# First pass of an attention and FFN layer: two stages per tile made into one pipeline of 16 slots

**Profiler page.** How to read it: one execution, slowest core, us unless ns; L and a number is a source line. 1 busy time by engine, 2 the same in 40 slices (tenths; PEclk the granted TensorE clock), 3 DMA queues, 4 the chain that set the end, 5 groups by cost and what they waited for, 6 DMA issues and landing times.

```text
span 1793.9 us, 25117 instructions; the slowest of 8 cores (1784.1 to 1793.9 us)
## 1 busy us (share of the span) xinstructions
PE 1534.6 (86%) x8704; PEld 741.8 (41%) x8704; DVE 766.7 (43%) x1281; ACT 576.6 (32%) x1107; POOL 215.4 (12%) x351
## 2 busy tenths in 40 slices
PE   1686868686877787279999999999999999999998
PEld 1243434343433344134444444444444444444443
DVE  3666666666757665322422422423323223214212
ACT  1555655555555655111211112111112112112111
POOL 1001322212121303300100100100000001001000
PEclk9878888898989897689999999999999999999999
DMA  9695848577776689660120110210301201202101
GB/s 200 90 153 57 177 78 186 91 158 120 134 149 120 97 117 228 245 223 1 60 82 1 71 71 13 81 49 24 118 0 48 94 1 60 83 1 71 48 1 59
DMA packets 113338, 163.98 MB, mean 91 GB/s; under 512 B 70800, under 2 KB 71824, under 8 KB 112528
## 3 DMA queue, kind: packets, MB, share of 16 engines
q1 hardware_dynamic: 103936, 120.96, 26.4%
q0 software_dynamic: 9280, 41.42, 13.3%
HBM read 145.06 MB, written 60.82 MB: 115 GB/s over the span
## 4 chain that ended last, share of the span: by engine, by line
PE 72%; DVE 10%; ACT 5%; issue 5%; SPq 3%; DMA 3%; POOL 2%; DVEq 0%; ACTq 0%; POOLq 0%
PE ps L609 19%; PE ps L617 19%; PE ps L595 18%; PE ps L427 4%; PE ps L406 3%; PE ps L508 2%; DMA arena<-x 2%; ACT arena L672 2%; DVE stat L781 2%; DVE stat L782 1%; SPq L215 1%; DVE arena L822 1%; DVE arena L855 1%; POOL arena L333 1%; SPq L246 1%
## 5 line engine op out<-in xcount | busy, mean ns | idle before, releaser
L609 PE MATMUL ps<-arena 128*128 128x512 bf16 x1536 | 364.5, 381 | 1.1 <-DVE arena L938 1.1
L617 PE MATMUL ps<-arena 128*128 128x512 bf16 x1536 | 363.6, 380 | 0.0
L965 DVE SCALAR_TENSOR_TENSOR arena<-ps,arena 128x512 bf16<-128x512 f32 x192 | 132.8, 691 | 499.7 <-PE ps L617 499.7
L595 PE MATMUL ps<-arena 128*128 128x512 bf16 x1536 | 336.2, 379 | 0.0
L764 ACT ACTIVATE arena<-ps 128x512 bf16<-128x512 f32 x192 | 114.5, 596 | 507.3 <-PE ps L609 507.3
L313 POOL TENSOR_TENSOR stat<-stat,mhalf 128x1 f32<-128x1 f32 x128 | 70.7, 552 | 1396.8 <-DVE stat L787 1396.2
L609 PEld LDWEIGHTS ps<-arena 128*128 128x128 bf16 x1536 | 150.3, 98 | 183.5 <-issue 3.0
L617 PEld LDWEIGHTS ps<-arena 128*128 128x128 bf16 x1536 | 150.0, 98 | 182.6 <-issue 1.6
L595 PEld LDWEIGHTS ps<-arena 128*128 128x128 bf16 x1536 | 149.0, 98 | 176.7
L508 PE MATMUL ps<-arena 128*128 128x512 bf16 x512 | 147.7, 421 | 42.6 <-DVE arena L844 42.6
L672 ACT ACTIVATE arena<-ps,ngmax 128x128 bf16<-128x128 f32 x512 | 140.3, 415 | 60.8 <-DVE ngmax L827 60.8
(11 more groups left out here) (59 smaller groups left out, 1342.6 us busy)
## 6 DMA issues: line engine op xcount, KB each, us to landing
arena<-x SPq DMA_DIRECT2D x64, 512.0 KB, 9.3
arena<-x_d SPq DMA_DIRECT2D x64, 512.0 KB, 4.9
x_d<-arena POOLq DMA_DIRECT2D x32, 512.0 KB, 5.0
y<-arena SPq DMA_DIRECT2D x32, 512.0 KB, 2.6
v_d<-arena SPq DMA_DIRECT2D x8, 1024.0 KB, 4.3
arena<-v_d SPq DMA_DIRECT2D x128, 64.0 KB
arena<-wg_b SPq DMA_DIRECT2D x3, 2048.0 KB, 20.5
arena<-wu_b SPq DMA_DIRECT2D x3, 2048.0 KB, 23.5
```

What stands on the lines that cost most here:

```text
L595: mm = e.matmul(ps[:, b, :], hb[:, k, s * 128:(s + 1) * 128], wd[:, k, half * 512:(half + 1) * 512], start=(k == 0), stop=(k == 23))
L609: mm = e.matmul(ps[:, m % 2, :], wg[:, k, m * 128:(m + 1) * 128], xT2[:, k, :], start=(k == 0), stop=(k == 7))
L617: mm = e.matmul(ps[:, 2 + m % 2, :], wu[:, k, m * 128:(m + 1) * 128], xT2[:, k, :], start=(k == 0), stop=(k == 7))
L965: e.scalar_tensor_tensor(hb[:, m, :], ps[:, 2 + m % 2, :], QSCALE, hb[:, m, :], ALU.mult, ALU.mult).then_inc(v_h, 1)
```

**Starting point.**

| what | us |
|---|---|
| measured, median of 3 | 1934.84 |
| lowest and highest of them | 1795.81, 1995.78 |
| the profiled execution | 1795.44 |
| its span on the slowest core | 1793.9 |
| TensorE busy in the span (matmul) | 1534.6 (86%) |
| VectorE, ScalarE, GpSimd busy | 766.7, 576.6, 215.4 |

**Task.**

```python
# per token: x (1024), 16 heads of 64, latent 256, hidden 3072
h  = layernorm(x)
q  = rope(h @ Wq + bq)
kv = (h @ Wdown + bdown) @ Wup + bup
k, v = split(kv); k = rope(k)
att = softmax(einsum('bthd,btgd->bthg', q, k) / 8)     # 16 x 16 per token
o  = einsum('bthg,btgd->bthd', att, v)
x  = x + layernorm(o @ Wout + bout)
h  = layernorm(x)
g, u = h @ (w_gate / 127).T, h @ (w_up / 127).T
x  = x + layernorm((silu(g) * u) @ (w_down / 127).T)
```

**Patch.**

- The two stages of a tile become 16 slots. Each slot has one step of scores, and by turns one step of turned weights or one of outputs. The projections are dealt out over the slots by a table (`dense`), which all engines follow: those of the next tile, and the output projection of the tile itself, a row block at a time as soon as its outputs are there.
- PSUM is split anew: two banks for scores, one each for turned weights, outputs and sums, and a ring of three for all projections in the order of `RING`.
- Queries and keys have two buffers each; exponentials have room for 4 steps and no longer for a tile; the loads of x have two row blocks of 128 tokens in flight, not four.
- Values go through DRAM in two halves of a tile.
- The output bias, and half of the value bias, come in as a matmul with 33 rows (12 more 128x512 matmuls a tile); ScalarE copies the projected output out of PSUM and half of the values; VectorE no longer adds the output bias; GpSimd normalises the projected output (before: ScalarE) and adds epsilon (before: VectorE).
- The weights of the second pass are loaded from early in the last tile's slots.

```diff
--- before.py
+++ after.py
...
+RING = ("xp2", "xp3", "v4", "v5", "v6", "v7", "lat0", "lat1", "wo6", "wo7", "k0", "q0", "k1", "k2", "q1", "k3",
+        "wo0", "k4", "wo1", "k5", "q2", "k6", "q3", "k7", "wo2", "v0", "v1", "wo3", "v2", "v3", "q4", "q5",
+        "q6", "q7", "wo4", "wo5", "xp0", "xp1", "none")
+SLOTS = 16
...
+        def ring_bank(name):
+            return B_RING + RING.index(name) % 3
+        def dense(T, s, part, xp, lat, keys, queries, values, wout):
...
+            if part == 0:
+                if s == 0:
+                    xp(T + 1, 2)
+                    xp(T + 1, 3)
+                elif s == 1:
+                    values(T, 6)
+                    values(T, 7)
+                elif s == 2:
+                    lat(T + 1, 1)
+                elif s == 3:
+                    wout(T - 1, 7)
+                elif s in (4, 5):
+                    queries(T + 1, s - 4)
+                elif s in (6, 7):
+                    wout(T, s - 6)
+                elif s in (8, 9):
+                    queries(T + 1, s - 6)
+                elif s in (10, 11):
+                    wout(T, s - 8)
+                elif s in (12, 13):
+                    queries(T + 1, 2 * s - 20)
+                else:
+                    wout(T, s - 10)
+            else:
+                if s == 0:
+                    values(T, 4)
+                    values(T, 5)
+                elif s == 1:
+                    lat(T + 1, 0)
+                elif s == 2:
+                    wout(T - 1, 6)
+                elif s == 3:
+                    keys(T + 1, 0)
+                elif s == 4:
+                    keys(T + 1, 1)
+                    keys(T + 1, 2)
+                elif s <= 9:
+                    keys(T + 1, s - 2)
+                elif s <= 11:
+                    values(T + 1, 2 * s - 20)
+                    values(T + 1, 2 * s - 19)
+                elif s <= 13:
+                    queries(T + 1, 2 * s - 19)
+                elif s == 15:
+                    xp(T + 2, 0)
+                    xp(T + 2, 1)
...
+            def turn_v(t, half):
+                n = 2 * t + half
+                e.wait_ge(v_v, 2 * n + 2)
+                e.wait_ge(a_v, 2 * n + 2)
+                if n > 0:
+                    e.wait_ge(s_vz, 256 * n)
+                e.dma_start(v_d[256 * half:256 * (half + 1), :].rearrange("(s p) d -> p s d", p=128),
+                            vtm[:, 2 * half:2 * half + 2, :]).then_inc(s_vs, 16)
+                e.wait_ge(s_vs, 16 * (n + 1))
                 if t > 0:
-                    e.wait_ge(s_vz, 256 * t)
-                e.dma_start(v_d.rearrange("(s p) d -> p s d", p=128), vtm).then_inc(s_vs, 16)
-                e.wait_ge(s_vs, 16 * (t + 1))
-                if t > 0:
-                    e.wait_ge(p_av, 8 * t)
+                    e.wait_ge(p_av, 8 * (t - 1) + 4 * half + 4)
...
-                    src = v_d.rearrange("(j t) (g d) -> g t j d", t=8, g=H)[g]
...
+                    src = v_d.rearrange("(j t) (g d) -> g t j d", t=8, g=H)[g, :, 32 * half:32 * half + 32, :]
+                    dst = vz[p0:p0 + 8, 64 + 4096 * half:64 + 4096 * (half + 1)].rearrange(
+                        "p (j e) -> p j e", e=128)[:, :, 0:64]
...
+            for T in range(-1, TILES):
+                if T >= 0:
+                    turn_v(T, 1)
+                    load_xr(T, 0)
+                if T + 2 < TILES:
+                    load_xin(T + 2, 2)
+                    load_xin(T + 2, 3)
+                if T >= 0:
+                    load_xr(T, 1)
+                if T + 1 < TILES:
+                    turn_v(T + 1, 0)
+                if T == TILES - 1:
+                    e.wait_ge(p_q, 8 * TILES)
                     e.wait_ge(p_v, 8 * TILES)
                     for i in range(NCAST):
                         e.wait_ge(s_cast[i], 48)
...
             def add_x1(t, s):
                 n = 4 * t + s
+                s4 = stat[:, LNW, s, :]
                 root(LNW, s, v_varw, n + 1, g_nbw)
-                e.wait_ge(a_wn, n + 1)
+                e.wait_ge(g_nbw, n + 1)
+                e.wait_ge(a_wo, 2 * n + 2)
+                e.tensor_scalar(xm[:, n % 2, :], xm[:, n % 2, :], s4[:, 14:15], s4[:, 15:16], ALU.mult,
+                                ALU.add).then_inc(g_wn, 1)
+                e.wait_ge(g_wn, n + 1)
                 e.wait_ge(s_xr[n % 3], 16 * (n // 3 + 1))
                 e.tensor_tensor(xr[:, n % 3, :], xr[:, n % 3, :], xm[:, n % 2, :], ALU.add).then_inc(g_x1, 1)
                 e.wait_ge(g_x1, n + 1)
...
+            for T in range(-1, TILES):
+                ln1(T + 2, 0)
+                if T >= 1:
+                    add_x1(T - 1, 3)
+                if 0 <= T < NCAST:
+                    e.wait_ge(p_T, 8 * T + 1)
+                    cast(T)
+                ln1(T + 2, 1)
+                if T >= 0:
+                    add_x1(T, 0)
+                ln1(T + 2, 2)
+                if T >= 0:
+                    add_x1(T, 1)
+                ln1(T + 2, 3)
+                if T >= 0:
+                    add_x1(T, 2)
...
+            def free_ring(name, T):
+                n = len(RING) * T + RING.index(name) - 3
+                while n >= -2 * len(RING) and not wait_read(RING[n % len(RING)], n // len(RING)):
+                    n -= 3
+                return ring_bank(name)
...
+            def keys(t, c):
+                if not 0 <= t < TILES:
+                    return
+                if c == 0:
                     e.wait_ge(a_lat, 2 * (t + 1))
...
+            def wout(t, g):
+                if not 0 <= t < TILES:
+                    return
+                s, half = g // 2, g % 2
+                if t == 0 and g == 0:
+                    e.wait_ge(s_wo, 16)
+                if half == 0:
+                    e.wait_ge(v_o, 8 * t + 2 * s + 2)
+                b = free_ring("wo%d" % g, t if g < 6 else t + 1)
+                e.matmul(ps[:, b, :], c_two, bo[0:33, half * 512:(half + 1) * 512], start=True, stop=False)
+                for c in range(8):
+                    mm = e.matmul(ps[:, b, :], aoT[:, c, s * 128:(s + 1) * 128],
+                                  wo[:, c, half * 512:(half + 1) * 512], start=False, stop=(c == 7))
+                mm.then_inc(p_wo, 1)
...
+            def scores(n):
+                if not 0 <= n < NQ * TILES:
+                    return
+                t, i = divmod(n, NQ)
...
-                if i < 2 and t > 0:
-                    e.wait_ge(v_pt, 8 * (t - 1) + 7 + i)
-                elif i == 2:
-                    e.wait_ge(v_v, 8 * t + 6)
-                elif i >= 3:
-                    e.wait_ge(a_exp, NQ * t + i - 2)
+                if n >= 2:
+                    e.wait_ge(a_exp, n - 1)
...
+            def turn(n):
+                if not 0 <= n < NO * TILES:
+                    return
+                e.wait_ge(a_exp, 2 * n + 2)
+                if n >= 1:
+                    e.wait_ge(v_pt, n)
                 for g in range(8):
...
+            def attend(n):
+                if not 0 <= n < NO * TILES:
+                    return
+                t, o = divmod(n, NO)
+                if o % 4 == 0:
+                    e.wait_ge(s_vz, 256 * (2 * t + o // 4 + 1))
+                if n >= 1:
+                    e.wait_ge(v_o, n)
...
-            def project(t, s, part):
...
-                for c in (2 * part, 2 * part + 1):
-                    for half in range(2):
-                        mm = e.matmul(ps[:, b + half, :], aoT[:, c, s * 128:(s + 1) * 128],
-                                      wo[:, c, half * 512:(half + 1) * 512], start=(c == 0), stop=(c == 7))
...
-            for t in range(TILES):
-                for i in range(NQ):
-                    scores(t, i)
-                    if t > 0:
-                        project(t - 1, i // 4, i % 4)
-                n = t + 1
-                if n < TILES:
-                    xp(n)
-                    latent(n)
-                    turn(t, 0)
-                    keys(n, 0, 4)
...
+            e.wait_ge(s_const, 128)
+            xp(0, 0)
+            xp(0, 1)
+            for n in range(-SLOTS, SLOTS * TILES + 5):
+                T, s = divmod(n, SLOTS)
+                scores(n + 1)
+                dense(T, s, 0, xp, latent, keys, queries, values, wout)
+                if s % 2 == 1:
+                    turn((n - 1) // 2)
                 else:
-                    turn(t, 0)
-                    for o in range(NO):
-                        if o + 1 < NO:
-                            turn(t, o + 1)
-                        attend(t, o)
-            for s in range(SUB):
-                for part in range(4):
-                    project(TILES - 1, s, part)
+                    attend(n // 2 - 1)
+                dense(T, s, 1, xp, latent, keys, queries, values, wout)
...
-            def norm_wo(t, s):
-                n = 4 * t + s
-                st4 = stat[:, LNW, s, :]
-                e.wait_ge(g_nbw, n + 1)
```

(189 more changed lines are left out.)

522 lines of the change are left out of this document (170 added, 352 removed), and 6 rows, old and new, of the table _off.

**Estimate beforehand.** TensorE was taken to set a floor of about 67 us a tile, DMA 59, with waits giving 73. The sum 1795.4 - 86 - 30 + 10 = 1689 us was given as 1690, between 1635 and 1765.

**Effect.** The kernel now needs 4.9% less time.

| what | us |
|---|---|
| changed kernel, median of 4 | 1708.56 (1705.91 to 1709.89) |
| its profiled execution, span of the slowest core | 1709.19, 1707.6 |
| kernel before, profiled execution, span | 1795.44, 1793.9 |
| ratio to the kernel before | 0.9512, 95% interval 0.9494 to 0.9531 |

The median of 1934.84 us of the kernel before holds executions in which the cores of one die were granted a lower clock; undisturbed ones took 1792 to 1798 us, and the ratio compares only such executions. So the change takes 4.9% off.

A forecast was written before the change was run, and what follows sets the result against it.

The forecast's parts named there:

- The base of the forecast: Whole kernel: the starting time from which the savings were subtracted, 1795.4 us for the kernel before.
- The sum: Whole kernel: 1795.4 - 86 (tiles) - 30 (end of first pass) + 10 (filling and emptying) = 1689 us, second pass unchanged.
- The period of a tile: First pass: a tile goes from 85.3 to an estimated 73 us, saving 7 x 12.3 = 86 us over seven periods.
- TensorE as the floor of a tile: First pass: TensorE's work, with 2.6 us of added matmuls, sets a floor of about 67 us a tile.
- The ends of the first pass: Start and end of first pass: 30 us saved before the second pass, 10 us lost filling and emptying a longer pipeline.
- The strongest rival named in the prediction: First pass: slots follow one slow chain, cast traffic or VectorE's queue; tile 88 us, kernel about 1805; no separate chance given.

**Why the forecast of the size was wrong where it was.**

The prediction was 1690 us, between 1635 and 1765, and faster. The kernel takes 1708.6 us: 4.9% less than before (ratio 0.9512, 0.9494 to 0.9531), within the range.

**The main cause of the outcome** is that the projections are dealt out over all slots of a tile. One tile of the first pass takes 70.0 us and not 85.3, because TensorE is idle for 8.4 us of it and not 21.0, and its granted clock is 0.98 and not 0.88. With the projections of four slots in a lump, and everything else of the change kept, a tile took 95.6 us and the kernel 1876 us, 4.6% more than before. Of TensorE's 26.0 us of idle time in such a tile, 16.0 were waits for the turned weights and the exponentials, in slots left without projections, and 10.0 were waits for the ring of three banks within a lump, so the lumps cost more than the old order did. With the projected output copied by ScalarE and normalised by GpSimd, and the old order kept, a tile stayed at 85.3 us and the ratio was 0.9979.

**The base of the forecast, the first step that failed.** The sum started from the profiled execution, 1795.4 us, and so forecast 5.9% off where 4.9% was measured. The median of the kernel before stood at 1934.84 us, and against that 1690 us is 12.7% off. The sum promised 106 us; read against the median, the same 1690 us promises 245, and the change gave 86. The sum named its base, but the forecast did not say that it is to be read against 1795.4 us only.

**The period of a tile, forecast at 73 us, came to 70.0.** The direction and the mechanism held: gaps between the stages filled, the clock steadier. The size was too small, 86 us for seven tiles where 103 were gained between the first tile's scores and the last's. The waits that shrank are legible in the trace of before: the output projection's for the last outputs fell from 6.3 to 2.5 us a tile, and that of the scores for the exponentials, 25.5 us in all, went. I had let more of them stay.

**TensorE as the floor of a tile: wrong.** The prediction let TensorE's 67 us set the floor. That number was read at a mean clock of 0.89; at 0.98 its busy time in a tile came to 61.6 us, with the 12 new matmuls in it. Leaving out these bias matmuls, 21 us in all, gave back 3 us of the kernel's time and nothing in a tile: TensorE's busy time fell by 3.5 us and its idle time rose by 2.9, and over the eight cores a tile took 69.3 to 69.9 us, where the changed kernel takes 68.2 to 70.0. Moving ScalarE's normalisation of x one slot later, which takes no work away, brought a tile from 70.0 to 66.9 us (65.0 to 67.4 over the eight cores) and the kernel to 1687.6 us (ratio 0.9412). Its wait of 1.37 us for GpSimd and its own 1.24 us had held the eviction behind them, and that had held TensorE, 3 us in each tile. So the 12 matmuls that the change added are almost free. What the change put on GpSimd (its busy time a tile went from 20.1 to 26.7 us) stands before the scalar that ScalarE waits for, with three DMA issues for the weights; what it costs by itself was not tried. By the Trainium skill, "TensorE: Matmul & The Clock Gate", the paragraph on engine queue depths, ScalarE and VectorE take their instructions strictly in order; the trace agrees, since the eviction at 418.63 us, whose matmuls were done at 416.2, started only after the normalisation that had waited 1.37 us for GpSimd.

**The ends of the first pass: the step that made the forecast too low.** The prediction counted 30 us saved at the end and 10 lost in filling and emptying the pipeline, 20 us net in favour. Measured: 10.9 saved at the end, 27.9 lost at the start, 17 us net against. This step alone is off by 37 us, more than the 17 us by which the tiles were better than forecast; together they are the 20 us between 106 saved and 86. That the total is only 20 us off is in part luck, as the two errors have opposite signs.

- At the start, the first scores come at 99.6 us and not at 71.7. 16.5 us of that are there before the first latent matmul (57.0 against 40.5 us). With four loads of x in flight instead of two, 7.4 us of it came back at that point and 6 us in the kernel's time. The prediction had read the two buffers of x in the diff and given them no cost. Of the other 9, the trace puts 6.7 us before VectorE's clearing of the buffer of the values, where the fourth load of x is issued later, behind further loads of masks, and lands later; no run took them back. What makes the 11 us that the slots take longer from there to the first scores was not tried.
- At the end, I took it that the weights and x would come earlier. Measured from the last tile's first scores, the first weights were issued after 29.8 us and before after 31.0, and the first late load of x after 62.6 and before after 60.7. The changed order still issues the last loads of x after 12.6 MB of weights on one queue: the last three issues of weights alone took 23.9 us, and the load behind them 16.54 us to land. What was saved lies behind that load, where GpSimd had two additions left and not four. With those loads moved ahead of the last weights, GpSimd was done 13 us earlier, but the second pass only 3 us: the first load of the read-back of its first tile then took 18.07 us behind the same weights. With the read-back moved as well, the second pass started 15.4 us earlier than in the changed kernel. By the Trainium skill, "DMA: Bandwidth & Descriptors", the section on queues, rings and completion order, each DMA engine takes the descriptors of one ring in the order in which they stand in it; the trace fits, with 18.07 us for the first load of the read-back behind all the weights and 11.6 us for the same load ahead of the last two parts of them.

**The strongest rival named in the prediction**, the slots falling into step with one slow chain, was right in kind, a chain through an in-order engine, and wrong in its engine and size: it runs from GpSimd over ScalarE to TensorE and holds about 3 us a tile, not the 18 that a tile of 88 us would have needed, and VectorE's queue is not in it. The values' trip through DRAM held TensorE twice, for 8.0 us in the first tile and 3.5 in the last, and not in the tiles between.

**What to carry to other kernels.**

Where a tile has a stage limited by waits and one limited by TensorE, deal the dense work out over the steps of the other by one table for all engines: here this took 15 us from 85, at engines 56 to 75% busy, while lighter engines alone gave nothing. Count the ends by themselves: list what each queue issues ahead of the first and of the last load that a stage needs, as a load behind 12.6 MB of weights took 16 to 18 us to land. After such a change look for the in-order engine that waits for a scalar of another in front of an eviction; moving one kind of instruction by a slot was worth 1% (ratio 0.9412 against 0.9512).

**What the runs showed of the hardware.**

- TensorE's granted clock was higher where it idled less. With idle time of 21.0 us in a tile of 85.4 it was 0.88 as a mean, with 26 of 95.6 in lumps 0.89, with 11.3 of 69.4 and with 8.4 of 70.0 it was 0.98. In the same work, busy time fell from 64.4 to 61.6 us although 12 matmuls were added.
- On GpSimd, scaling and shifting a 128x1024 f32 tile in place took 1.19 us and adding two such tiles 2.35 us; ScalarE had taken 1.3 us for the first.
- Loads did not get faster by being more: with seven loads of x of 512 KB issued in the first 60 us, up to four in flight, the median time to landing was 16.8 us, with six, two in flight, 9.4 us.
